# Mask first on the SP queue, engine orders rewritten, and the second token tile's projection in column halves: a cross-attention layer on eight cores

## The chip, the cores and the metric

The kernel runs on the 8 NeuronCores of one Trainium2 chip, one program on all of them, with no exchange between cores. The metric is device microseconds of the slowest core: whichever core ends last gives the time. TensorE (PE), VectorE (DVE), ScalarE (ACT), GpSimd (POOL) and SyncE (SP) each run their own list of instructions in order, and wait for each other through semaphores.

## The reference

A cross-attention block with 32 query heads and 8 key heads of 16 channels, followed by a residual and a layer norm. Per batch (4) there are 512 tokens of 512 channels and a context of 64 rows:

```python
q = hidden_state @ Wq + bq              # 512 -> 512
k = encoder_hidden_state @ Wk + bk      # 512 -> 128
v = encoder_hidden_state @ Wv + bv
scores = einsum('bkgld,bksd->bkgls', q, k) / sqrt(16) + encoder_attention_mask
attn = softmax(scores, axis=-1)
out = einsum('bkgls,bksd->bkgld', attn, v) @ Wo + bo
x = out + hidden_state
y = (x - mean(x)) * rsqrt(var(x) + 1e-6) * gamma + beta
```

## The kernel before

Each core takes 256 of the 2048 tokens (T = 256), as two token tiles of 128 (t = 0, 1). The 512 query channels are four chunks of 128 (c = 0 to 3), each with two groups of heads (q = 0, 1). PSUM has eight banks of 128 x 512: `ps_s` (four, used two per chunk in turn), `ps_y` (two, one for each token tile), `ps_o` and `ps_w`.

The order of everything is written out by hand, one list per engine. TensorE's list is: six matmuls of zeros that open banks; `spread_mask` (L257, the mask copied to all head groups through a matmul into `ps_w`); then `keys()` (L241, needs `ctx_wk`), `repeat_keys()` (L250, needs VectorE's `kt`), `queries(c)` (L293: eight f32 steps per chunk over the four 128-row parts of x, needs `wq_x_top`, `x_low`, and for c > 0 its own piece of `wq`), `values()` (L266, needs `wv`), `scores(c)` (L305), `shift(c)` (L317, subtracts row maxima that VectorE worked out), `outputs(c)` (L340, probabilities times values), `turn_outputs(c)` (L349, a transpose) and `project(c)` (L366 to L368 and L362, output projection into `ps_y`). `keep_busy(n, bank)` issues n further matmuls of zeros (L371); one stands after the mask's matmul, one after `keys()` and one after `repeat_keys()`.

`project` writes chunks 0 to 2 as three fp32r matmuls of 512 columns per tile (high times high, high times low, low times high: L366, L367, L368) and chunk 3 as one f32 matmul (L362). The residual was put into the bank before by ScalarE's `place(t)` (L445). VectorE's `measure` (L603, L605), `scale_of` (L609), `centre` (L612) and `finish` (L620) then make the layer norm, tile 0 wholly before tile 1, and SP stores tile 0 in one transfer and tile 1 in two.

Loads are all issued at the start by SP, one after another, in the order of use: `ctx_wk` (L209), `wq_x_top` (L210), `x_low` (L211), `wq[0]` (L212), `wv` (L213), the other `wq`, residual, bias, `wo`, gamma and beta. Only the mask (64 KB, 32 partitions) is issued by ScalarE (L467). No load waits for anything but its place in its queue.

Of the kernel before, what the change touches and what calls it, by code (L numbers as in the profile page):

```python
# [16 lines left out]
ALU = mybir.AluOpType  # L17
ACT = mybir.ActivationFunctionType
# [5 lines left out]
P = 128  # L24
CORES = 8
B, L, S, D = 4, 512, 64, 512
# [27 lines left out]
def cross_attention(nc, mask_s, wq_x_top, x_low, ctx_wk, wv, wq, wo, x_n, bo, gamma_beta, out):  # L54
    with ExitStack() as ctx:
        def sb(name, shape, dt=F32):
            return ctx.enter_context(nc.sbuf_tensor(name, shape, dt))
# [45 lines left out]
        o_last = sb("o_last", [P, T])  # L103
        stats = sb("stats", [P, NT, 6])
        mean_var = sb("mean_var", [P, NT, 2])
# [95 lines left out]
        def x_rows(k):  # L201
            return x_top_sb[:, k, :] if k < NK // 2 else x_low_sb[:, k - NK // 2, :]

        def rows_of(q):
            return slice(q * P // 2, (q + 1) * P // 2)

        @block.sync
        def _(sp):
            sp.dma_start(ctx_wk_raw[:], ctx_wk).then_inc(ctx_in, 16)  # L209
            sp.dma_start(wq_x_top_sb[:], wq_x_top).then_inc(x_top_in, 16)  # L210
            sp.dma_start(x_low_sb[:], x_low).then_inc(x_low_in, 16)  # L211
            sp.dma_start(wq_sb[:, 0], wq[0]).then_inc(wq_in[0], 16)  # L212
            sp.dma_start(wv_sb[:], wv).then_inc(wv_in, 16)  # L213
            for c in range(2, NC):
                sp.dma_start(wq_sb[:, c - 1], wq[c - 1]).then_inc(wq_in[c - 1], 16)
            sp.dma_start(res[:], x_n).then_inc(res_in, 16)
            sp.dma_start(bo_sb[:], bo.rearrange("(o n) -> o n", o=1).broadcast_to([P, D])).then_inc(bo_in, 16)
            for h in range(2):
                cs = slice(h * NC // 2, (h + 1) * NC // 2)
                sp.dma_start(wo_raw[:, cs, :], wo[:, cs, :]).then_inc(wo_in[h], 16)  # L220
            sp.dma_start(gamma_beta_sb[:], gamma_beta.rearrange("(o v) n -> o v n", o=1).broadcast_to([P, 2, D])).then_inc(gamma_beta_in, 16)

            sp.wait_ge(y_ready, 1)
            sp.dma_start(out[0], y[:, 0, :]).then_inc(stored[0], 16)
            for p in range(2):
                cols = slice(p * D // 2, (p + 1) * D // 2)
                sp.wait_ge(y_ready, 2 + p)
                sp.dma_start(out[1, :, cols], y[:, 1, cols]).then_inc(stored[1 + p], 16)
            for n in range(3):
                sp.wait_ge(stored[n], 16)  # L230

        @block.tensor
        def _(pe):
# [116 lines left out]

            def project(c, tiles=range(NT)):

                if c < NC - 1:
                    pe.wait_ge(wo_lo_ready, c + 1)
                    pe.wait_ge(o_lo_done, NT * (c + 1))
                for t in tiles:
                    if c == 0:
                        pe.wait_ge(placed, t + 1)
                    if c == NC - 1:
                        pe.wait_ge(wo_in[1], 16)  # L360
                        pe.wait_ge(o_last_done, t + 1)
                        mm(ps_y[:, t, :], o_last[:, t * P:(t + 1) * P], wo_raw[:, c, :], start=False, stop=True,  # L362
                           skip_group_check=True).then_inc(y_done, 1)
                        continue
                    oh, ol = (o[:, c, t * P:(t + 1) * P] for o in (o_hi, o_lo))
                    mm(ps_y[:, t, :], oh, wo_hi[:, c, :], start=False, stop=False, skip_group_check=True)  # L366
                    mm(ps_y[:, t, :], oh, wo_lo[:, c, :], start=False, stop=False, skip_group_check=True)  # L367
                    mm(ps_y[:, t, :], ol, wo_hi[:, c, :], start=False, stop=False, skip_group_check=True)  # L368

# [14 lines left out]
            spread_mask()  # L384
            keep_busy(1, ps_y[:, 0, :])
            keys()
            keep_busy(1, ps_y[:, 0, :])
            repeat_keys()
            keep_busy(1, ps_y[:, 0, :])
            queries(0)  # L390
            queries(1, (0, 1))
            scores(0)
            queries(1, (2, 3))
            values()
            queries(2, (0, 1))
            turn_values()
            scores(1)
# [4 lines left out]
            scores(2)  # L402
            outputs(0)
            scores(3)
            shift(2)
            outputs(1)
            turn_outputs(0)
            outputs(2)
            shift(3)
            project(0)  # L410
            turn_outputs(1)
            turn_outputs(2)
            for t in range(NT):
                outputs(3, tiles=(t,))
            project(1, (0,))
            turn_outputs(3, (0,))
            project(2, (0,))
            project(3, (0,))
            turn_outputs(3, (1,))
            project(1, (1,))  # L420
            project(2, (1,))
            project(3, (1,))

        @block.scalar
        def _(act):
# [16 lines left out]

            def place(t):
                act.wait_ge(res_ready, t + 1)
                go(ps_y[:, t, :], res[:, t, :], ACT.Copy).then_inc(placed, 1)  # L445

# [19 lines left out]

            act.dma_start(mask_s_sb[0:HALF, :], mask_s).then_inc(mask_in, 16)  # L467
            act.wait_ge(eps_set, 1)
# [25 lines left out]
            place_mask(3)  # L494
            wo_high(0)
            act.wait_ge(y_opened, NT)
            place(0)
            exps(2)
            o_high(0)

            act.wait_ge(k_ready, NC)
            place(1)
            wo_high(1)
            wo_high(2)
            exps(3)
            o_high(1)
            o_high(2)
            for t in range(NT):
# [3 lines left out]
        def _(dve):  # L512
# [78 lines left out]
            for c in range(1, NC - 1):  # L591
                invert_sums(c)
                divide(c)
            o_low(1)
            o_low(2)
            for t in range(NT):
                tile = slice(t, t + 1)
                invert_sums(3, tile)
                divide(3, tile)

            def measure(t):
                dve.wait_ge(y_done, t + 1)
                v.bn_stats(stats[:, t, :], ps_y[:, t, :]).then_inc(stats_done, 1)  # L603
                dve.wait_ge(stats_done, t + 1)
                v.bn_aggr(mean_var[:, t, :], stats[:, t, :]).then_inc(mean_done, 1)  # L605

# [4 lines left out]
            def centre(t):  # L611
                v.scalar_tensor_tensor(centred[:, t, :], ps_y[:, t, :], mean_var[:, t, 0:1], gamma_beta_sb[:, 0, :],  # L612
                                       ALU.subtract, ALU.mult).then_inc(centred_done, 1)

            def finish(t, pieces):
                dve.wait_ge(centred_done, t + 1)
                dve.wait_ge(rstd_done, t + 1)
# [4 lines left out]

            dve.wait_ge(gamma_beta_in, 16)
            measure(0)
            scale_of(0)
            centre(0)
            finish(0, 1)
            measure(1)
            scale_of(1)
# [106 lines left out]
```

## Time and profile before

| what | value |
|---|---|
| time, median of 3 runs | 43.77 us (43.72 to 43.79) |
| time of the profiled execution | 44.19 us |
| its span, slowest core (core 0) | 42.5 us |
| spans of the eight cores | 39.8 to 42.5 us |
| busy in core 0: PE, DVE, ACT, POOL | 33.6, 21.3, 18.8, 9.4 us |
| DMA moved per core | 5.23 MB |

The time of the profiled execution lies 1.7 us above its span. A span begins with the first instruction of a core and ends with its last.

### The profile page before, as it was taken

To read this page: it belongs to the slowest core of one execution; us is meant where nothing else is said; L and a number is where in the kernel's file an instruction comes from. 1 tells how busy PE (TensorE), PEld (TensorE's weight loads), DVE (VectorE), ACT (ScalarE), POOL (GpSimd) and SP (SyncE) were. 2 spreads that over 40 slices of the span, in tenths; PEclk is the share of its full clock that TensorE was granted. 3 is DMA by queue.
4 is the path that set the end of the run, shared out by engine and by line. 5 is a ranking of instruction groups with operands and counts; after the bars stand their busy time and mean duration, and the time that the engine had idled before them with its cause. 6 is when DMAs were issued, how large, how long until landed. Compare 5 with 4: busy or idle time off the path is not lost.

```text
span 42.5 us, 788 instructions; the slowest of 8 cores (39.8 to 42.5 us)
## 1 busy us (share of the span) xinstructions
PE 33.6 (79%) x291; PEld 22.4 (53%) x291; DVE 21.3 (50%) x59; ACT 18.8 (44%) x40; POOL 9.4 (22%) x16
## 2 busy tenths in 40 slices
PE   1994830999999999999999988999999999900000
PEld 1220300858886668758846844797788748100000
DVE  1870000024900399069602989999439119998800
ACT  0850069940022007699979964589860201000000
POOL 2570000200000000000199208304990000505000
PEclk9999999555999999999999999999999999999995
DMA  0079959998998996982000000000000000006061
GB/s 0 6 123 362 254 212 265 257 228 324 374 378 174 185 152 224 417 359 96 0 0 15 0 0 0 0 15 0 0 0 8 0 0 0 0 0 247 0 214 33
DMA packets 2211, 5.23 MB, mean 123 GB/s; under 512 B 256, under 2 KB 512, under 8 KB 2208
## 3 DMA queue, kind: packets, MB, share of 16 engines
q1 hardware_dynamic: 2160, 5.12, 41.6%
q10 hardware_dynamic: 48, 0.07, 1.0%
q8 instruction: 2, 0.03, 0.3%
q14 instruction: 1, 0.01, 0.1%
HBM read 4.66 MB, written 0.52 MB: 122 GB/s over the span
## 4 chain that ended last, share of the span: by engine, by line
PE 59%; DVE 16%; DMA 15%; issue 1%; DVEq 1%
DMA ctx_wk_raw<-ctx_wk 15%; PE ps_w L293 9%; PE ps_s L305 8%; PE ps_s L317 5%; PE ps_y L293 5%; PE ps_o L293 4%; PE ps_s L340 4%; DVE stats L603 3%; DVE centred L612 3%; DVE half_max L527 3%; DVE y L620 3%; PE ps_y L250 3%; PE ps_y L366 3%; PE ps_o L241 3%; PE ps_w L340 3%; PE ps_y L371 3%
## 5 line engine op out<-in xcount | busy, mean ns | idle before, releaser
L527 DVE TRANSPOSE_TENSOR_REDUCE half_max<-ps_s 128x16 f32<-128x512 f32 x8 | 5.2, 694 | 6.5 <-PE ps_s L305 6.5
L653 POOL TENSOR_TENSOR res<-res,bo_sb 128x512 f32<-128x512 f32 x2 | 2.5, 1266 | 13.5 <-DVE max_rows L562 13.5
L639 POOL TENSOR_TENSOR wo_lo<-wo_raw,wo_hi 128x512 fp32r<-128x512 f32 x3 | 3.8, 1277 | 4.4 <-ACT wo_hi L464 2.4
L441 ACT ACTIVATE probs<-ps_s 128x512 f32<-128x512 f32 x8 | 4.3, 597 | 0.9 <-PE ps_s L317 0.9
L305 PE MATMUL ps_s<-queries_t,k_blk 64*128 64x256 f32 x32 | 4.5, 401 | 0.0
L460 ACT ACTIVATE ps_s<-mask_sb 128x512 f32<-128x512 f32 x8 | 4.4, 604 | 0.1
L305 PEld LDWEIGHTS ps_s<-queries_t,k_blk 64*128 64x128 f32 x32 | 2.8, 186 | 1.2 <-issue 1.1
L371 PE MATMUL ps_y<-zeros 128*128 128x512 bf16 x5 | 2.6, 567 | 0.9 <-POOL zeros L641 0.9
L577 DVE TENSOR_SCALAR kt<-ps_o,ctx_wk_raw 128x64 f32<-128x64 f32 x1 | 0.3, 284 | 5.4 <-PE ps_o L241 5.4
L366 PE MATMUL ps_y<-wo_hi,o_hi 128*128 128x512 f32 x6 | 2.8, 463 | 0.0
L317 PE MATMUL ps_s<-max_rows,neg_pick 128*128 128x512 bf16 x8 | 2.4, 384 | 0.3 <-DVE max_rows L562 0.3
L430 ACT ACTIVATE queries_t<-ps_w,ctx_wk_raw 128x256 f32<-128x256 f32 x2 | 1.0, 488 | 3.5 <-PE ps_w L293 3.5
L671 POOL TENSOR_TENSOR rstd<-var_eps,neg_half 128x1 f32<-128x1 f32 x2 | 1.1, 560 | 6.2 <-DVE var_eps L609 6.2
L241 PE MATMUL ps_o<-ctx_wk_raw 128*64 128x64 f32 x16 | 1.1, 321 | 1.6 <-DMA ctx_wk_raw<-ctx_wk 1.6
L367 PE MATMUL ps_y<-wo_lo,o_hi 128*128 128x512 f32 x6 | 2.4, 398 | 0.0
L368 PE MATMUL ps_y<-wo_hi,o_lo 128*128 128x512 f32 x6 | 2.4, 392 | 0.0
L603 DVE BATCH_NORM_STATS2 stats<-ps_y 128x6 f32<-128x512 f32 x2 | 1.4, 696 | 1.8 <-PE ps_y L362 1.8
L241 PEld LDWEIGHTS ps_o<-ctx_wk_raw 128*64 128x64 f32 x16 | 0.9, 221 | 2.3 <-DMA ctx_wk_raw<-ctx_wk 2.3
L518 DVE TENSOR_TENSOR k_blk<-ps_y,ctx_wk_raw 128x256 f32<-128x256 f32 x4 | 1.4, 417 | 1.3 <-PE ps_y L250 1.3
L362 PE MATMUL ps_y<-wo_raw,o_last 128*128 128x512 f32 x4 | 2.0, 591 | 0.0
L371 PE MATMUL ps_s<-zeros 128*128 128x512 bf16 x4 | 1.9, 635 | 0.0
L484 ACT ACTIVATE vt_rep<-ps_o,ctx_wk_raw 128x256 f32<-128x256 f32 x1 | 0.5, 473 | 3.1 <-PE ps_o L266 3.1
(88 smaller groups left out, 63.6 us busy)
## 6 DMA issues: line engine op xcount, KB each, us to landing
wo_raw<-wo SPq DMA_DIRECT2D x2, 512.0 KB, 12.4
wq_sb<-wq SPq DMA_DIRECT2D x3, 256.0 KB, 8.8
wq_x_top_sb<-wq_x_top SPq DMA_DIRECT2D x1, 512.0 KB, 7.3
res<-x_n SPq DMA_DIRECT2D x1, 512.0 KB, 9.6
gamma_beta_sb<-gamma_beta SPq DMA_DIRECT2D x1, 512.0 KB, 13.1
ctx_wk_raw<-ctx_wk SPq DMA_DIRECT2D x1, 392.0 KB, 6.5
x_low_sb<-x_low SPq DMA_DIRECT2D x1, 256.0 KB, 7.5
wv_sb<-wv SPq DMA_DIRECT2D x1, 256.0 KB, 8.6
```

The lines of the kernel that those rows point to most:

```text
L241: last = mm(ps_o[side, 0:S], ctx_wk_sb[:, k, S + side.start:S + side.stop], ctx_wk_sb[:, k, 0:S], start=k == 0, stop=k == NK - 1)
L293: last = mm(query_bank(c)[:, 0:T], weights[:, k, :], x_rows(k), start=k == 0 and c != 1, stop=k == NK - 1, skip_group_check=True)
L305: last = mm(ps_s[:, c % 2, q, half * T:(half + 1) * T], k_blk[r, c, half, :], queries_t[r, c, :], start=False, stop=half == 1, skip_group_ ...
L317: mm(ps_s[:, c % 2, q, :].rearrange("p (h n) -> p h n", h=2), neg_pick[:, q, :], rows, start=False, stop=True, skip_group_check=True).then ...
L340: last = mm(bank[side, at:at + GRP * VW], probs[:, c, q, half, t * P + side.start:t * P + side.stop], v_blk[:, QPC * c + q, half].rearrang ...
L366: mm(ps_y[:, t, :], oh, wo_hi[:, c, :], start=False, stop=False, skip_group_check=True)
L371: return mm(bank, zeros[:, 0:1].broadcast_to([P, P]), zeros[:, 0:1].broadcast_to([P, D]), start=True, stop=True, skip_group_check=True)
L441: go(probs[:, c, q].rearrange("p h n -> p (h n)"), ps_s[:, c % 2, q, :], ACT.Exp).then_inc(exp_done, 1)
L460: go(ps_s[:, c % 2, q, :], mask_sb[:], ACT.Copy).then_inc(mask_placed, 1)
L527: v.tensor_reduce(half_max[:, q], ps_s[:, c % 2, q, :].rearrange("p (h n r) -> p h n r", h=2, r=BLK), AX.X, ALU.max, apply_transpose=True) ...
L603: v.bn_stats(stats[:, t, :], ps_y[:, t, :]).then_inc(stats_done, 1)
L639: gp.tensor_tensor(wo_lo[:, c, :], wo_raw[:, c, :], wo_hi[:, c, :].bitcast(F32), ALU.subtract).then_inc(wo_lo_ready, 1)
```

## The change

The mask is loaded by SP, ahead of all else, and no longer by ScalarE; on SP `wv` and `wq[0]` change places. TensorE's list is rewritten in several places. The second token tile's output lives in two banks of 256 used columns each (`ps_y[:, 1]` and `ps_s[:, 1, 0]`), is projected by column halves, and its statistics, its centring and its residual are done half by half. ScalarE's and VectorE's lists follow.

```diff
+        def y_pieces(t):
+            if t == 0:
+                return ((ps_y[:, 0, :], slice(0, D)),)
+            return ((ps_y[:, 1, 0:D // 2], slice(0, D // 2)), (ps_s[:, 1, 0, 0:D // 2], slice(D // 2, D)))
...
+            sp.dma_start(mask_s_sb[0:HALF, :], mask_s).then_inc(mask_in, 16)
             sp.dma_start(ctx_wk_raw[:], ctx_wk).then_inc(ctx_in, 16)
             sp.dma_start(wq_x_top_sb[:], wq_x_top).then_inc(x_top_in, 16)
             sp.dma_start(x_low_sb[:], x_low).then_inc(x_low_in, 16)
+            sp.dma_start(wv_sb[:], wv).then_inc(wv_in, 16)
             sp.dma_start(wq_sb[:, 0], wq[0]).then_inc(wq_in[0], 16)
-            sp.dma_start(wv_sb[:], wv).then_inc(wv_in, 16)
...
+            def project(c, t, piece=0):
+
+                bank, cols = y_pieces(t)[piece]
+                pe.wait_ge(placed, 1 + t + piece)
...
+                mm(bank, oh, wo_hi[:, c, cols], start=False, stop=False, skip_group_check=True)
+                mm(bank, oh, wo_lo[:, c, cols], start=False, stop=False, skip_group_check=True)
+                mm(bank, ol, wo_hi[:, c, cols], start=False, stop=False, skip_group_check=True)
...
             spread_mask()
-            keep_busy(1, ps_y[:, 0, :])
+            keep_busy(3, ps_y[:, 0, :])
             keys()
             keep_busy(1, ps_y[:, 0, :])
             repeat_keys()
-            keep_busy(1, ps_y[:, 0, :])
             queries(0)
-            queries(1, (0, 1))
+            values()
             scores(0)
-            queries(1, (2, 3))
-            values()
+            queries(1)
+            turn_values()
             queries(2, (0, 1))
-            turn_values()
...
             outputs(0)
+            outputs(1, (0,))
             scores(3)
             shift(2)
-            outputs(1)
+            outputs(1, (1,))
...
-            act.dma_start(mask_s_sb[0:HALF, :], mask_s).then_inc(mask_in, 16)
...
-            wo_high(0)
             act.wait_ge(y_opened, NT)
             place(0)
+            wo_high(0)
             exps(2)
+            wo_high(1)
             o_high(0)
+            wo_high(2)
             act.wait_ge(k_ready, NC)
             place(1)
-            wo_high(1)
-            wo_high(2)
             exps(3)
             o_high(1)
+
+            act.wait_ge(exp_done, QPC * NC - 1)
+            place(1, 1)
             o_high(2)
...
+            def measure(t, piece=0):
+                dve.wait_ge(y_done, 1 + t + piece)
+                v.bn_stats(stats[:, t + piece, :], y_pieces(t)[piece][0]).then_inc(stats_done, 1)
...
             def centre(t):
+                for bank, cols in y_pieces(t):
+                    v.scalar_tensor_tensor(centred[:, t, cols], bank, mean_var[:, t, 0:1], gamma_beta_sb[:, 0, cols],
+                                           ALU.subtract, ALU.mult).then_inc(centred_done, 1)
```

TensorE's list from the mask's matmul to the second chunk's scores, first of before. A row is a line of the kernel, the operation, what it writes and reads, and how many stand in a row.

```order
L257 MATMUL ps_w<-mask_s_sb,mask_pick 128x512
L371 MATMUL ps_y<-zeros 128x512
L241 MATMUL ps_o<-ctx_wk_raw 64x64 x8
L371 MATMUL ps_y<-zeros 128x512
L250 MATMUL ps_y<-kt,pick 64x64 x8
L371 MATMUL ps_y<-zeros 128x512
L293 MATMUL ps_w<-wq_x_top_sb 128x256 x2
L293 MATMUL ps_w<-x_low_sb,wq_x_top_sb 128x256 x2
L293 MATMUL ps_y<-wq_x_top_sb,wq_sb 128x256 x2
L305 MATMUL ps_s<-queries_t,k_blk 128x256 x4
L293 MATMUL ps_y<-x_low_sb,wq_sb 128x256 x2
L266 MATMUL ps_o<-ctx_wk_raw,wv_sb 64x64 x8
```

The same stretch of the changed kernel:

```order
L263 MATMUL ps_w<-mask_s_sb,mask_pick 128x512
L375 MATMUL ps_y<-zeros 128x512 x3
L247 MATMUL ps_o<-ctx_wk_raw 64x64 x8
L375 MATMUL ps_y<-zeros 128x512
L256 MATMUL ps_y<-kt,pick 64x64 x8
L299 MATMUL ps_w<-wq_x_top_sb 128x256 x2
L299 MATMUL ps_w<-x_low_sb,wq_x_top_sb 128x256 x2
L272 MATMUL ps_o<-ctx_wk_raw,wv_sb 64x64 x8
L311 MATMUL ps_s<-queries_t,k_blk 128x256 x4
L299 MATMUL ps_y<-wq_x_top_sb,wq_sb 128x256 x2
L299 MATMUL ps_y<-x_low_sb,wq_sb 128x256 x2
```

Two zero matmuls moved in ahead of the keys, one behind `repeat_keys` is gone, and the values (which need `wv`) stand where the first half of the second chunk's queries (which need `wq[0]`) stood.

TensorE's list at the end, from the last chunk's outputs to the last matmul of tile 0 (the fp32r and f32 matmuls that write 128x512), of before:

```order
L340 MATMUL ps_o<-v_blk,probs 64x68 x8
L340 MATMUL ps_s<-v_blk,probs 64x68 x8
L366 MATMUL ps_y<-wo_hi,o_hi 128x512
L367 MATMUL ps_y<-wo_lo,o_hi 128x512
L368 MATMUL ps_y<-wo_hi,o_lo 128x512
L349 MATMUL ps_o<-ident,o_norm 128x128
L366 MATMUL ps_y<-wo_hi,o_hi 128x512
L367 MATMUL ps_y<-wo_lo,o_hi 128x512
L368 MATMUL ps_y<-wo_hi,o_lo 128x512
L362 MATMUL ps_y<-wo_raw,o_last 128x512
```

Of the changed kernel, from the same place to the first rows of the second half of tile 1 (128x256 into `ps_s`):

```order
L346 MATMUL ps_o<-v_blk,probs 64x68 x8
L370 MATMUL ps_y<-wo_hi,o_hi 128x512
L371 MATMUL ps_y<-wo_lo,o_hi 128x512
L372 MATMUL ps_y<-wo_hi,o_lo 128x512
L346 MATMUL ps_s<-v_blk,probs 64x68 x8
L355 MATMUL ps_o<-ident,o_norm 128x128
L370 MATMUL ps_y<-wo_hi,o_hi 128x512
L371 MATMUL ps_y<-wo_lo,o_hi 128x512
L372 MATMUL ps_y<-wo_hi,o_lo 128x512
L364 MATMUL ps_y<-wo_raw,o_last 128x512
L370 MATMUL ps_s<-wo_hi,o_hi 128x256
L371 MATMUL ps_s<-wo_lo,o_hi 128x256
```

The second tile's outputs moved behind the first tile's projection of chunk 1, and half of tile 1's projection of chunk 0 moved behind the last matmul of tile 0.

## Rows read from the trace of the kernel before

**Rows 1.** Spans and mean granted TensorE clock, three of eight cores.
```profile
core 0: 42.5 us, clock 0.948
core 1: 41.0 us, clock 0.980
...
core 3: 41.9 us, clock 0.979
```

**Rows 2.** Timeline, core 0: start, us, engine, line, tile, [idle before, releaser].
```profile
4.39 1.13 PE L257 MATMUL ps_w<-mask_s_sb,mask_pick 128*128 128x512 f32 x2 [0.70 <-DMA mask_s_sb<-mask_s]
...
7.35 1.12 PE L241 MATMUL ps_o<-ctx_wk_raw 128*64 128x64 f32 x16 [1.62 <-DMA ctx_wk_raw<-ctx_wk]
```

**Rows 3.** One stretch of core 0: busy time per engine, granted clock, DMA share, GB/s.
```profile
7.30:10.70 3.40, 3.33 (x35) 2.54 (x36) 0.80 (x3) 1.72 (x5) 0.30 (x1) 0.50 0.97 269
```

**Rows 4.** Chain that ended last, core 3: start, us, what.
```profile
4.92 2.08 PE ps_w L257 x2
...
7.42 1.05 PE ps_o L241 x16
...
10.19 1.73 PE ps_w L293 x8
```

**Rows 5.** Chain that ended last, core 4.
```profile
3.69 2.00 PE ps_w L257 x2
5.69 0.22 PE ps_y L371
```

**Rows 6.** Timeline, core 6, keys and repeated keys.
```profile
6.72 0.69 PE L241 MATMUL ps_o<-ctx_wk_raw 128*64 128x64 f32 x16 [0.91 <-DMA ctx_wk_raw<-ctx_wk]
...
7.96 0.69 PE L250 MATMUL ps_y<-kt,pick 128*64 128x64 f32 x16 [0.23 <-DVE kt L577]
```

**Rows 7.** Timeline, core 1, queries of chunk 1.
```profile
10.69 1.13 PE L293 MATMUL ps_y<-wq_x_top_sb,wq_sb 128*128 128x256 f32 x4 [0.96 <-DMA wq_sb<-wq]
```

**Rows 8.** Line 212 (the first wq) on core 7: issue, and time to landing.
```profile
L212 SPq DMA_DIRECT2D wq_sb<-wq x1: 429/429/429, 2.2 to 2.2; - x1
...
DMA to landing us min/median/max: 8.8/8.8/8.8
```

**Rows 9.** Chain that ended last, core 0, scores and last chunk's outputs.
```profile
13.35 1.06 PE ps_s L305 x8
...
31.15 0.62 PE ps_o L340 x16
31.77 0.47 PE ps_s L340 x16
32.25 0.42 PE ps_y L366
32.67 0.23 PE ps_y L367
```

**Rows 10.** Timeline, core 0, from the last row maxima to the statistics of tile 1.
```profile
28.15 0.45 DVE L562 STREAM_TRANSPOSE max_rows<-max_cols 128x256 bf16<-128x256 bf16 x1
28.71 0.61 PE L317 MATMUL ps_s<-max_rows,neg_pick 128*128 128x512 bf16 x2
...
36.15 1.02 PE L362 MATMUL ps_y<-wo_raw,o_last 128*128 128x512 f32 x2
37.44 0.69 DVE L603 BATCH_NORM_STATS2 stats<-ps_y 128x6 f32<-128x512 f32 x1
```

**Rows 11.** Groups by shape, core 0: operation, count, busy us, mean ns.
```profile
L366 PEld LDWEIGHTS ps_y<-wo_hi,o_hi 128*128 128x128 f32 x6 | 1.1, 188 | 0.7 <-issue 0.5
L620 DVE SCALAR_TENSOR_TENSOR y<-centred,rstd,gamma_beta_sb 128x256 f32<-128x256 f32 x2 | 0.9, 482 | 0.1
L620 DVE SCALAR_TENSOR_TENSOR y<-centred,rstd,gamma_beta_sb 128x512 f32<-128x512 f32 x1 | 0.8, 750 | 0.1
```

**Rows 12.** DMA issues, core 0: KB each, us from issue to landing.
```profile
out<-y SPq DMA_DIRECT2D x2, 128.0 KB, 1.8
mask_s_sb<-mask_s ACTq DMA_DIRECT2D x1, 64.0 KB, 3.6
```

More of the change, by code:

```diff
@@ L103, in cross_attention @@
         o_last = sb("o_last", [P, T])
-        stats = sb("stats", [P, NT, 6])
+        stats = sb("stats", [P, NT + 1, 6])
         mean_var = sb("mean_var", [P, NT, 2])
@@ L349, in turn_outputs @@
                     nc.tensor.transpose(turned_place(c, t), o_norm[:, c, t, :], ident[:]).then_inc(o_t_done, 1)
[L351 to L368, printed above, removed]
+            def project(c, t, piece=0):
+                bank, cols = y_pieces(t)[piece]
+                pe.wait_ge(placed, 1 + t + piece)
+                if c == NC - 1:
+                    pe.wait_ge(wo_in[1], 16)
+                    pe.wait_ge(o_last_done, t + 1)
+                    mm(bank, o_last[:, t * P:(t + 1) * P], wo_raw[:, c, cols], start=False, stop=True,
+                       skip_group_check=True).then_inc(y_done, 1)
+                    return
+                pe.wait_ge(wo_lo_ready, c + 1)
+                pe.wait_ge(o_lo_done, NT * (c + 1))
+                oh, ol = (o[:, c, t * P:(t + 1) * P] for o in (o_hi, o_lo))
+                mm(bank, oh, wo_hi[:, c, cols], start=False, stop=False, skip_group_check=True)
+                mm(bank, oh, wo_lo[:, c, cols], start=False, stop=False, skip_group_check=True)
+                mm(bank, ol, wo_hi[:, c, cols], start=False, stop=False, skip_group_check=True)
             def zero_bank(bank):
@@ L409, in _ @@
             shift(3)
-            project(0)
+            project(0, 0)
             turn_outputs(1)
+            project(0, 1, 0)
             turn_outputs(2)
-            for t in range(NT):
-                outputs(3, tiles=(t,))
-            project(1, (0,))
+            outputs(3, tiles=(0,))
+            project(1, 0)
+            outputs(3, tiles=(1,))
             turn_outputs(3, (0,))
-            project(2, (0,))
-            project(3, (0,))
+            project(2, 0)
+            project(3, 0)
+            project(0, 1, 1)
             turn_outputs(3, (1,))
-            project(1, (1,))
-            project(2, (1,))
-            project(3, (1,))
+            for piece in range(2):
+                project(1, 1, piece)
+                project(2, 1, piece)
+                project(3, 1, piece)
         @block.scalar
@@ L441, in exps, with place @@
                     go(probs[:, c, q].rearrange("p h n -> p (h n)"), ps_s[:, c % 2, q, :], ACT.Exp).then_inc(exp_done, 1)
-            def place(t):
+            def place(t, piece=0):
                 act.wait_ge(res_ready, t + 1)
-                go(ps_y[:, t, :], res[:, t, :], ACT.Copy).then_inc(placed, 1)
+                bank, cols = y_pieces(t)[piece]
+                go(bank, res[:, t, cols], ACT.Copy).then_inc(placed, 1)
             def o_high(c):
@@ L594, in _, with combine @@
             o_low(1)
+            invert_sums(3, slice(0, 1))
+            divide(3, slice(0, 1))
             o_low(2)
[L596 to L605, printed above, removed]
+            invert_sums(3, slice(1, 2))
+            divide(3, slice(1, 2))
+            def measure(t, piece=0):
+                dve.wait_ge(y_done, 1 + t + piece)
+                v.bn_stats(stats[:, t + piece, :], y_pieces(t)[piece][0]).then_inc(stats_done, 1)
+            def combine(t):
+                n = 1 + t
+                dve.wait_ge(stats_done, t + n)
+                v.bn_aggr(mean_var[:, t, :], stats[:, t:t + n, :].rearrange("p n s -> p (n s)")).then_inc(mean_done, 1)
             def scale_of(t):
@@ L611, in centre @@
             def centre(t):
-                v.scalar_tensor_tensor(centred[:, t, :], ps_y[:, t, :], mean_var[:, t, 0:1], gamma_beta_sb[:, 0, :],
-                                       ALU.subtract, ALU.mult).then_inc(centred_done, 1)
+                for bank, cols in y_pieces(t):
+                    v.scalar_tensor_tensor(centred[:, t, cols], bank, mean_var[:, t, 0:1], gamma_beta_sb[:, 0, cols],
+                                           ALU.subtract, ALU.mult).then_inc(centred_done, 1)
             def finish(t, pieces):
-                dve.wait_ge(centred_done, t + 1)
+                dve.wait_ge(centred_done, 1 if t == 0 else 3)
                 dve.wait_ge(rstd_done, t + 1)
@@ L624, in _ @@
             measure(0)
+            combine(0)
             scale_of(0)
@@ L627, in _ @@
             finish(0, 1)
-            measure(1)
+            measure(1, 0)
+            measure(1, 1)
+            combine(1)
             scale_of(1)
```

## The prediction

> **What bounds the kernel now.** I read the spans first: 41.0 to 42.5 us on the cores shown [rows 1], the same program on each, so something before the common part differs. Next the chain that ended last, core by core. From the first `queries(0)` on TensorE hardly pauses: core 3 begins it at 10.19 and ends at 41.9, 31.7 us later [rows 1, 4]; core 0, at 42.5, must have begun near 10.8. What sets the time is when the slowest core gets to `queries(0)`, then 31.7 us.
>
> Three things hold that start up. (a) The mask: it lands 3.6 us after its issue on core 0 [rows 12]. The opening zeros end at 3.69 (core 4, which does not wait) [rows 5]; core 0 begins the mask's matmul at 4.39, core 3 at 4.92 [rows 2, 4]. (b) `ctx_wk`: on core 0 TensorE sits idle 1.62 us and begins the keys at 7.35 [rows 2]. (c) TensorE's pace: behind that idle time the granted clock is 0.50, the 1.2 GHz level, from 7.3 to 10.7 [rows 3]; the keys take 1.12 us there, 0.69 on core 6, where the idle time was 0.91 [rows 2, 6]. Core 3, late with the mask, takes 1.05 for them [rows 4]. A fourth lies in wait: on core 1 TensorE had its first queries done and stood 0.96 us until `wq[0]` came, at 10.65 [rows 7]; on core 7 that transfer lands at 2.2 + 8.8 = 11.0 [rows 8]. From core 1's 10.69 to its end are 30.3 us [rows 1, 7].
>
> **The start, worked out.** Mask at SP's head: nothing of its own core is ahead of it. From below I take the store of 128 KB, 1.8 us, from above 3.6 [rows 12]; issued at 0.8 it lands between 2.6 and 4.4, and I take 2.8, near the store, since the queue is empty. Then its matmul begins at 3.69 everywhere and ends at 5.69 (2.00 us), and three zeros of 0.22 [rows 5] end at 6.35. `ctx_wk` is issued one issue later, 0.43 us (the length of an issue [rows 8]); its bytes then share with no mask, so its landing moves by 0 to 0.43. Keys 0.69, `kt` until the next matmul 0.55, repeated keys 0.69 [rows 6]: queries begin 1.93 after the keys. The second zero sits in the wait for `kt`; the third, behind the repeated keys, is gone (0.3 at full clock, taken as in 1.93).
>
> Core 0: keys at 7.35 to 7.8, queries at 9.3 to 9.7 instead of 10.8. Core 3: its keys waited for the mask's matmul (4.92 + 2.08 [rows 4]), so `ctx_wk` came no later than 7.42; queries at 9.35 at the latest, not 10.19. No core can begin before 6.35 + 1.93 = 8.28.
>
> Then the fourth transfer. Behind `queries(0)` (1.73) now stand the values, which need `wv`, in the SP place that `wq[0]` had. Bytes ahead are the same 64 KB of mask included; from 0 to 0.43 later again, and I take 0.2, as DMA is busy throughout (share 0.97 [rows 3]). So core 7 cannot pass 11.0 + 0.2, core 1 10.65 + 0.2; with 30.3 behind: 41.5 and 41.1. Core 0 gives 9.5 + 31.7 = 41.2. The slowest is then near 41.5 instead of 42.5: **-1.0 us**, now bound by a transfer (range -0.6 to -1.2). Swapping values and queries moves equal work: nothing.
>
> The Trainium skill (DMA: Bandwidth & Descriptors, Issuing engines are not separate DMA queues) says that transfers run on the same 16 DMA engines whoever issues them, and that another issuer saves only issuing time. By it the mask's move buys nothing and costs SP one issue. What the trace shows is a mask of 64 KB that takes twice as long as a store of 128 KB [rows 12], in the company of `ctx_wk`; the place in the queue, not the issuer, is what I count on.
>
> **The middle.** Eight of chunk 1's output matmuls go ahead of `scores(3)`. But the last maxima are ready at 28.60 whatever TensorE does, and `shift(3)` starts at 28.71 [rows 10]: at most -0.1.
>
> **The tail.** VectorE's tile 0 follows tile 0's last matmul, and tile 1's statistics start when it is done with tile 0 (37.44), not when TensorE is (36.15 + 1.02 = 37.17) [rows 10]. So two things count: when tile 0 is done, and VectorE's own work for tile 1. Tile 0's path loses three steps of 0.23 [rows 9] and gets three halves. A half-width step: 0.12 if the weight load hides (256 columns are half of 0.23), 0.19 if it is the load's own 188 ns [rows 11]; the scores, whose loads also stand at about 0.19 each, go at 1.06 / 8 = 0.13 [rows 9], so I take 0.12. That is -0.35. The burst of outputs is cut in two: entering costs 0.62 - 0.47 = 0.15, leaving 0.42 - 0.23 = 0.19 [rows 9]: +0.3. Net 0. VectorE's halves: y in two takes 2 x 482 against 750 ns, but they overlap when queued; centring and statistics each pay the fixed part once more, at most 0.21 and by overlap about half that: +0.2 for both. TensorE behind tile 0 has one half-block more and fifteen half steps, ending about 2.8 us after it, and VectorE wants the last half some 3.0 after it: cover of 0.2. Tail: **+0.1** (0 to +0.3), and if a half step were 0.19, fifteen times 0.07 is +1.05, less the cover: +0.85.
>
> The skill (TensorE: Matmul & The Clock Gate, LDWEIGHTS) puts a load of 128 columns at columns over 1.2 GHz; an estimate from it is 0.107 us, just what 256 columns take to stream. By it the halves go at the lower pace and the tail is as above; the 188 ns of the row would be latency, not rate.
>
> ScalarE: the mask's issue leaves its list (it started with a table load beside it: nothing), one 256-column residual copy is added before `exps(3)` and one after, and one full copy and one conversion leave that place: no later than before. POOL and the two new waits on `placed` follow ScalarE.
>
> **Sum.** -1.0 - 0.05 + 0.1 = -0.95 on the profiled execution's 44.19 (span 42.5 and 1.7 around it), so 43.25. That execution lies 0.42 above the median of 43.77, by a badly placed core 0, which the new start trims; from the median I take two thirds: about **43.1**.
>
> **Rivals.** A measurement here tells 0.2% (0.09 us) from nothing.
> 1. Forecast: the start gains, then a landing binds. 43.1, itself 42.7 to 43.5. Chance 0.60.
> 2. More: transfers not later at all, the worst core at 41.0 to 41.2. Only core 0 and core 7 [rows 8] speak for the present limit. 42.5. Chance 0.15.
> 3. The start gains, but halves are paced by weight loads (188 ns [rows 11]), +0.85: 43.9. For it: the loads' length; against it: the scores' 0.13. Chance 0.05.
> 4. The change doesn't do what it says: the mask comes no earlier, since its bytes and those of `ctx_wk` share the DMA either way and still take 3.6 us [rows 12], and all of SP's transfers come 0.43 later, so core 7 ends at 41.7 and late cores keep their slow keys: 43.7 to 43.8, no change. Chance 0.10.
> 5. Slower, by one mechanism: `ctx_wk` 0.43 later on a core like core 0. TensorE has then waited from 6.35 (or 5.5, if its mask's matmul takes 1.13 [rows 2]) to 7.8, between the 0.91 that kept the clock and the 1.62 that lost it [rows 2, 6]. If it is lost: keys 1.12, 0.55, repeated keys 1.12, queries at 10.6, then 31.7: 42.3, and 1.7 with the tail: 44.1. It decides if most executions have such a core, with `ctx_wk` behind 7.5. Against it: two zeros more cover 0.44. Chance 0.10.
>
> The 8-in-10 range is 42.5 to 43.8, leaving out the ends of 2, 3 and 5. Faster by over 0.2%: cases 1, 2 and a third of 4, 0.78; same: the rest of 4 and a little of 3, 0.07; slower: 0.15.
>
> **What would show it.** In the new profile: the mask's matmul at 3.7 on every core; keys at 0.69 at a granted clock of 1.00; TensorE waiting for `wv` before the values on the slowest core, near 11; `shift(3)` tied to the maxima; half-width steps of 0.12; statistics of the last half without a wait. Wrong it would be if the slowest core shows 0.50 after the keys' wait, or if its statistics wait for TensorE.

## The result, and the profile after

The changed kernel takes 42.35 us (median of 4 runs, 42.17 to 42.58); the kernel before took 43.78 beside it on the same chip (4 runs, 43.72 to 43.80). The ratio is 0.968, 95% interval 0.963 to 0.973: 1.43 us faster, where 0.67 was forecast, and below the range. Times and ratios here and below are of undisturbed executions alone; the traces of `b_mask_first`, `b_mask_swap`, `b_swap_only`, `a_wq0_own` and `a_whole_tile` are of executions in which the cores of one die ran over 1% longer.

The profiled execution took 42.58 us with a span of 40.9. First its eight cores, to hold against [rows 1]: span, mean granted TensorE clock.

```profile
core 0: 40.5 us, clock 0.997
core 1: 40.5 us, clock 0.972
core 2: 40.9 us, clock 0.975
core 3: 40.6 us, clock 0.963
core 4: 40.5 us, clock 0.960
core 5: 40.3 us, clock 0.978
core 6: 40.2 us, clock 0.988
core 7: 40.0 us, clock 0.993
```

The cores lay between 39.8 and 42.5; now they lie between 40.0 and 40.9. The fastest core has not become faster, and the late ones are gone. That is the shape of a gain at the start: what differed from core to core went away. The common part behind it is nearly as long as it was, but not for the same reasons, as the runs below show.

The mask's transfer on core 2, which answers to [rows 12] (KB, us to landing), and the transfer in fourth place, `wv`, which answers to [rows 8]:

```profile
wv_sb<-wv SPq DMA_DIRECT2D x1, 256.0 KB, 7.6
mask_s_sb<-mask_s SPq DMA_DIRECT2D x1, 64.0 KB, 1.8
```

```profile
L218 SPq DMA_DIRECT2D wv_sb<-wv x1: 432/432/432, 2.6 to 2.6; - x1
...
DMA to landing us min/median/max: 7.6/7.6/7.6
```

The mask takes 1.8 us on this core, as a store of 128 KB did in [rows 12], and up to 2.2 on the others. Read on every core, it lands at 2.6 to 3.0 us instead of 3.7 to 4.9. The fourth transfer lands at 2.6 + 7.6 = 10.2 on core 2, the latest of the eight (8.9 to 10.2, mean 9.5). Before, `wq[0]` in that place landed at 8.5 to 11.0, mean 9.9.

TensorE's timeline on core 3, which was the late core of [rows 4]:

```profile
3.48 1.92 PE L263 MATMUL ps_w<-mask_s_sb,mask_pick 128*128 128x512 f32 x2
5.19 1.49 PE L375 MATMUL ps_y<-zeros 128*128 128x512 bf16 x3
6.61 0.82 PE L247 MATMUL ps_o<-ctx_wk_raw 128*64 128x64 f32 x16
...
7.98 0.69 PE L256 MATMUL ps_y<-kt,pick 128*64 128x64 f32 x16 [0.24 <-DVE kt L586]
8.60 1.13 PE L299 MATMUL ps_w<-wq_x_top_sb 128*128 128x256 f32 x4
```

The mask's matmul follows the opening zeros without a wait, and on all eight cores it begins at 3.48 in this view (3.69 in the chain, where a piece starts when the one before it ends). On this core TensorE has no idle time above 0.24; cores 1, 2, 5 and 6 wait 0.4 to 0.9 for `wq_x_top`. Keys take 0.82 here and 0.69 on the others, where [rows 2, 4] had 1.12 and 1.05. Where the mask's matmul takes its full 1.9 us, as here, the three zeros end at 6.6, and the keys wait for them and not for `ctx_wk` (landed at 4.5 on this core).

The chain that ended last, now on core 2: start, us, what.

```profile
1.70 7.08 DMA wq_x_top_sb<-wq_x_top
8.78 0.14 issue
8.91 1.96 PE ps_w L299 x8
10.88 0.62 PE ps_o L272 x16
...
26.42 0.46 DVE max_rows L571
26.92 0.60 PE ps_s L323 x2
```

The chain starts with `wq_x_top`, third in SP's queue, which lands at 8.8 on this core; the prediction had no term for it. `queries(0)` begins at 8.91, the latest of the eight cores (7.93 to 8.91), where before they ran from 8.08 to 10.69. The values start at 10.88, when the queries are done; `wv` had landed 0.7 earlier. From `queries(0)` to the end of the span are 32.0 us. `shift(3)` still starts behind the last maxima, as in [rows 10]: the gain of the start came through to the end, less about 0.2.

TensorE's and VectorE's timeline of core 0 at the end:

```profile
34.11 0.28 PE L372 MATMUL ps_s<-wo_hi,o_lo 128*128 128x256 f32 x1
...
34.59 0.60 PE L364 MATMUL ps_s<-wo_raw,o_last 128*128 128x256 f32 x2
35.04 0.43 DVE L612 BATCH_NORM_STATS2 stats<-ps_y 128x6 f32<-128x256 f32 x1
35.38 0.42 DVE L612 BATCH_NORM_STATS2 stats<-ps_s 128x6 f32<-128x256 f32 x1
```

TensorE ends its last half at 34.59 + 0.60 = 35.19, and VectorE takes it at 35.38: a cover of 0.2. Two statistics of 256 columns occupy 35.04 to 35.80, 0.76 where one of 512 took 0.69 [rows 10].

### The profile page after: what moved, and what is told of

The parts are those of the page before. It is cut to its first block, busy times and chain, and to the rows that moved or that the text cites. A ratio compares the mean times of both kernels' runs of the same rounds, so it can differ in the third digit from the quotient of the medians.

```text
span 40.9 us, 821 instructions; the slowest of 8 cores (40.0 to 40.9 us)
## 1 busy us (share of the span) xinstructions
PE 33.1 (81%) x303; PEld 22.7 (56%) x303; DVE 21.7 (53%) x61; ACT 19.0 (47%) x41; POOL 9.4 (23%) x16
## 4 chain that ended last, share of the span: by engine, by line
PE 45%; DVE 24%; DMA 17%; issue 3%; SPq 2%; DVEq 1%
DMA wq_x_top_sb<-wq_x_top 17%; PE ps_w L299 9%; PE ps_s L311 8%; DVE half_max L536 6%; PE ps_y L299 5%; PE ps_o L299 4%; PE ps_s L323 4%; DVE centred L625 4%; DVE stats L612 3%; DVE y L633 3%; PE ps_y L370 3%; PE ps_y L364 2%; PE ps_y L372 2%; PE ps_y L371 2%; PE ps_o L346 2%
## 5 line engine op out<-in xcount | busy, mean ns | idle before, releaser
L370 PE MATMUL ps_y<-wo_hi,o_hi 128*128 128x512 f32 (+1 forms) x6 | 2.5, 410 | 0.0
L372 PE MATMUL ps_y<-wo_hi,o_lo 128*128 128x512 f32 (+1 forms) x6 | 2.0, 339 | 0.0
L371 PE MATMUL ps_y<-wo_lo,o_hi 128*128 128x512 f32 (+1 forms) x6 | 2.0, 338 | 0.0
L477 ACT ACTIVATE mask_sb<-ps_w 128x512 f32<-128x512 f32 x1 | 0.6, 597 | 2.8 <-PE ps_w L263 2.8
L471 ACT ACTIVATE wo_hi<-wo_raw 128x512 fp32r<-128x512 f32 x3 | 1.9, 636 | 0.0
L346 PEld LDWEIGHTS ps_s<-v_blk,probs 128*64 128x64 f32 x48 | 1.6, 137 | 0.6 <-issue 0.4
L346 PE MATMUL ps_o<-v_blk,probs 128*64 128x68 f32 x48 | 1.9, 227 | 0.0
L346 PE MATMUL ps_s<-v_blk,probs 128*64 128x68 f32 x48 | 1.9, 227 | 0.0
```

The costliest lines, as they stand in the source:

```text
L346: last = mm(bank[side, at:at + GRP * VW], probs[:, c, q, half, t * P + side.start:t * P + side.stop], v_blk[:, QPC * c + q, half].rearrang ...
L370: mm(bank, oh, wo_hi[:, c, cols], start=False, stop=False, skip_group_check=True)
L371: mm(bank, oh, wo_lo[:, c, cols], start=False, stop=False, skip_group_check=True)
L372: mm(bank, ol, wo_hi[:, c, cols], start=False, stop=False, skip_group_check=True)
```

## The experiments

The theory after the result: (1) the head start of the mask removes the late start and the lost pace, (2) the swap of `wv` and `wq[0]` removes the next bound, (3) middle and tail give nothing. Its rivals: the queue the mask stands on matters, not the time; the swap is idle, as the prediction had it; the tail gives something. All ratios are to the kernel before, run on the same chip.

### The mask's place

The changed kernel with the mask on ScalarE's queue again:

```diff
-            sp.dma_start(mask_s_sb[0:HALF, :], mask_s).then_inc(mask_in, 16)
+            act.dma_start(mask_s_sb[0:HALF, :], mask_s).then_inc(mask_in, 16)
```

> The changed kernel, with the mask issued by ScalarE again. Theory A: the whole gain of the mask's place goes, ctx_wk and the fourth transfer land late again on some cores (6 to 7.3, and near 11), time 43.4 to 43.9. Theory B: only the mask's delay comes back, partly covered by the three zeros: 42.8 to 43.2. Theory C: 42.3 to 42.6.

Measured: 44.25 to 44.39 us, ratio 1.029 (1.014 to 1.044). Its slowest core, 3 (chain):

```profile
0.79 3.64 DMA mask_s_sb<-mask_s
...
4.47 2.07 PE ps_w L262 x2
6.54 1.28 PE ps_y L374 x3
7.82 1.05 PE ps_o L246 x16
...
9.44 0.99 PE ps_y L255 x16
10.43 1.92 PE ps_w L298 x8
```

This one line is worth more than the whole gain, and more than the 43.4 to 43.9 that were expected. The mask is 3.6 us under way, its matmul starts 0.8 late, then three zeros run in full before the keys, and these go at the slow pace: queries at 10.43. The three zeros presuppose an early mask.

The kernel before with the mask at SP's head alone:

```diff
+            sp.dma_start(mask_s_sb[0:HALF, :], mask_s).then_inc(mask_in, 16)
             sp.dma_start(ctx_wk_raw[:], ctx_wk).then_inc(ctx_in, 16)
...
-            act.dma_start(mask_s_sb[0:HALF, :], mask_s).then_inc(mask_in, 16)
```

> The kernel before, with one line moved: the mask is issued by SP ahead of all else instead of by ScalarE. Theory A (the mask on a second queue held up the transfers beside it; at the head of one queue it lands at 2.7 and everything behind it lands sooner than before): queries(0) of the slowest core begins at 8.9 to 9.2 instead of 10.2 to 10.8, the fourth transfer lands by 10.2 on all cores, time 42.3 to 42.6. Theory B (my prediction's: landings stay as they were, only the mask's matmul is earlier): the fourth transfer still binds near 11.0 to 11.2, time 43.0 to 43.3. Theory C (the gain comes from TensorE's new order and its zeros, not from the mask): 43.5 to 43.8.

> Same edit as the run of the mask alone (the kernel before, mask first on SP). If the landing of the fourth transfer, here wq[0] at up to 11.1, now ends the slowest core's start: its span is 11.1 + 30.3 = 41.4 and the time 43.0, ratio 0.98 to 0.985, and 0.5 above mask and swap together. If the mask alone is the whole gain: 42.4.

Measured: 0.990 (0.967 to 1.013), and on another chip 0.982 (0.973 to 0.991), median 42.70 against 43.60. The first is not told apart from no change. In its trace core 3, where `wq[0]` lands at 11.1, is the slowest, as forecast; in the second trace `wq[0]` lands at 10.5 at the latest, and the chain of the slowest core, 0, starts with `x_low`, which lands at 9.9.

Head start or queue? The kernel before, mask still on ScalarE's queue, but SP's first issue held back to 1.25 us:

```diff
+            sp.wait_ge(zeroed, 1)
             sp.dma_start(ctx_wk_raw[:], ctx_wk).then_inc(ctx_in, 16)
...
             v.memset(eps[:], EPS).then_inc(eps_set, 1)
+            v.memset(max_cols[:], 0.0).then_inc(zeroed, 1)
...
-            v.memset(max_cols[:], 0.0).then_inc(zeroed, 1)
```

> The kernel before with the mask still on ScalarE's queue at 0.79, but SP's first issue held back to about 1.25 (it waits for a memset of VectorE), so that the mask has its 0.43 us ahead of ctx_wk, on a second queue. If the head start is what helps: mask lands by 2.8, ctx_wk by 6, time 42.3 to 42.7. If the second queue itself does the harm: mask about 3.5 or later on some cores, ctx_wk up to 7, time 43.6 to 44.1.

Measured: 0.990 (0.983 to 0.997), median 43.37, a smaller gain than the 42.3 to 42.7 expected, and level with the mask first on SP. The mask lands at 2.6 to 3.0, `ctx_wk` at 4.7 to 5.9. The chain of its slowest core, 7:

```profile
2.62 8.43 DMA wq_sb<-wq
11.09 1.13 PE ps_y L294 x4
```

So for the mask's landing the queue does not matter, and the head start of 0.4 us does. The Trainium skill (DMA: Bandwidth & Descriptors, Issuing engines are not separate DMA queues) says that all issuers feed the same DMA engines; the trace agrees: the same landing of the mask, 2.6 to 3.0, from either. What then binds on this core is `wq[0]`, as forecast.

The mask on SP, but second:

```diff
             sp.dma_start(ctx_wk_raw[:], ctx_wk).then_inc(ctx_in, 16)
+            sp.dma_start(mask_s_sb[0:HALF, :], mask_s).then_inc(mask_in, 16)
...
-            act.dma_start(mask_s_sb[0:HALF, :], mask_s).then_inc(mask_in, 16)
```

> The kernel before with the mask on SP's queue, but behind ctx_wk. If one queue is what helps: ctx_wk lands by 5 on all cores, the mask soon after it at 4.5 to 5, the mask's matmul starts near 5, and the time is 43.2 to 43.8 with the fourth transfer by 10.2. If being first is what helps: ctx_wk is late again on some cores (6 to 7), the mask with it, time 44.5 or more.

Measured: 1.012 (1.002 to 1.023). The chain of core 1, span 42.6:

```profile
1.24 4.46 DMA mask_s_sb<-mask_s
5.75 2.08 PE ps_w L258 x2
...
8.25 1.05 PE ps_o L242 x16
```

Behind 392 KB the 64 KB take 4.46 us here (3.3 to 4.5 over the cores), and TensorE's keys go at the slow pace again.

### The swap of values and queries

The changed kernel with the old order of `wq[0]` and `wv` on SP, and of queries and values on TensorE:

```diff
-            sp.dma_start(wv_sb[:], wv).then_inc(wv_in, 16)
             sp.dma_start(wq_sb[:, 0], wq[0]).then_inc(wq_in[0], 16)
+            sp.dma_start(wv_sb[:], wv).then_inc(wv_in, 16)
...
             queries(0)
+            queries(1, (0, 1))
+            scores(0)
+            queries(1, (2, 3))
             values()
-            scores(0)
-            queries(1)
+            queries(2, (0, 1))
             turn_values()
-            queries(2, (0, 1))
```

> The changed kernel with wq[0] ahead of wv on SP, and chunk 1's first half of queries ahead of scores(0), as before. Equal work in another order, so the same time within 0.1: 42.25 to 42.45. If the fourth transfer bound (prediction), no change either; if scores(0) is bound by ScalarE's copy of the queries, the values covering it less than the queries, this is 0.05 to 0.1 faster.

Measured: 0.986 (0.981 to 0.991), median 43.16 over 11 runs, where 42.25 to 42.45 was expected. The chain of its slowest core, 4, span 41.5:

```profile
2.65 8.45 DMA wq_sb<-wq
11.13 1.13 PE ps_y L299 x4
12.26 1.06 PE ps_s L311 x8
13.33 1.06 PE ps_y L299 x4
14.39 0.62 PE ps_o L272 x16
15.01 1.06 PE ps_w L299 x4
```

This is the prediction's own picture: `wq[0]` lands at 11.1, 30.4 us follow, the span is 41.5, and the time 43.16. But it is the picture of a kernel that the prediction was not made for. A repeat of the changed kernel, beside other kernels:

> The changed kernel once more, beside the other three on one chip, as their measure: 42.2 to 42.5.

Measured: 0.975 (0.970 to 0.981), median 42.68 over 5 runs. Against it `a_no_swap` is 0.5 us slower, against the first measurement 0.8. Here two cores do wait for `wv`. The chain of one of them, core 1, span 40.7:

```profile
10.51 0.69 PE ps_o L272 x16
11.20 1.06 PE ps_s L311 x8
12.26 1.92 PE ps_y L299 x8
...
14.41 0.86 PE ps_w L299 x4
```

Held against the chain above, this shows a gain that needs no transfer to be earlier. The work is the same, twelve query steps and the values, but not the time: 1.13 + 1.06 + 1.06 + 0.62 = 3.87 us in the old order, 0.69 + 1.92 + 0.86 = 3.47 in the new. Four query steps take 0.86 when they follow other query steps, and 1.06 when they follow scores or values. The new order keeps them together. So from the start of what needs the fourth transfer to `shift(3)` there pass 16.45 us in the old order (11.13 to 27.58) and 16.06 in the new (10.51 to 26.57). On a core that does not wait, the old order's first group follows `queries(0)` and takes 0.86 too, and the difference is 0.1 to 0.2. Scores and values work on tiles of 64*128 and 128*64, query steps, shifts, transposes and zeros on 128*128; what of that makes the next group longer, no run here shows.

The swap put into the kernel before, by itself and with the mask first (the swap's edit as above, in reverse):

> The kernel before with the swap alone (wv ahead of wq[0] on SP, values ahead of scores(0)), the mask still on ScalarE. The slowest cores of before start their queries at 10.2 to 10.8, behind a late mask or a late ctx_wk, when wq[0] has landed by 10.6 or 11.0: nothing to gain there, 43.6 to 43.9. If the fourth transfer had bound the slowest core in most executions of before, it gains on its own: 43.2 or less.

> The kernel before with two things only: the mask first on SP, and wv ahead of wq[0] on SP with the values ahead of scores(0) on TensorE. Old zeros, middle and tail. If these two are the whole gain (the mask's 1.2 us of cold or idle TensorE, and a fourth transfer that is needed 1.7 us later): 42.2 to 42.5, level with the changed kernel. If the three zeros are needed as well: 42.6 to 42.9.

> Same edit as the run of mask and swap before (the kernel before with the mask first on SP, and wv with the values ahead of wq[0] and the queries of chunk 1), for more executions. If mask and swap are the whole gain: 42.2 to 42.6, ratio 0.965 to 0.972. If the zeros are needed: 42.7 or more.

Measured: the swap alone 0.993 (0.989 to 0.997), spans still up to 41.6, chain through a mask that lands at 4.2 and slow keys. No gain was expected here, as the slowest cores do not wait for the fourth transfer; about half of the 0.3 us is the order: from `queries(0)` to the end its cores take 31.60 on average, against 31.76 in the kernel before. Mask and swap: 0.970 (0.962 to 0.977), and on another chip 0.966 (0.956 to 0.975), median 41.90. There the mask alone gave 0.982. By the ratios, on some 43.7 us, the mask alone gives 0.4 to 0.8 us, the swap alone 0.3, and both 1.3 to 1.5.

Is it the place in the queue, or what stands in it? The changed kernel without the swap, `wq[0]` read from an array of its own instead of from one slice of `wq`:

```diff
-            sp.dma_start(wq_sb[:, 0], wq[0]).then_inc(wq_in[0], 16)
+            sp.dma_start(wq_sb[:, 0], wq0).then_inc(wq_in[0], 16)
...
+        "wq0": wq[1],
```

> The changed kernel without the swap, but with wq[0] as a tensor of its own in memory instead of the first part of the 768 KB wq. If where wq[0] lies is why it lands later in the fourth place (mean of eight cores 9.9 to 10.3, latest 11.0) than wv does (9.5 to 9.9, latest 10.2 to 10.7): mean 9.5 to 9.8, and the time is that of the changed kernel, ratio 0.97 to 0.976. If not, it stays at the time without the swap: ratio 0.983 to 0.99.

Measured: 0.980 (0.973 to 0.986), median 42.66 over 5 runs; `wq[0]` at 8.9 to 10.9, mean 9.8. The landing is what was expected if the array matters, the time lies between the two theories. But the question itself rests on little. In eight traces of undisturbed executions with `wv` in fourth place its mean landing over the cores is 9.5 to 10.2 and its latest 10.1 to 11.0; in five with `wq[0]` there, 9.7 to 10.3 and 10.4 to 11.0. In the trace of `b_mask_swap` `wv` lands at 11.7 on one core, and TensorE waits 1.76 us for it. That `wv` lands sooner in that place is not shown. The order's part is the one that is: from the moment the fourth transfer lets TensorE go on to the end, the three cores of `a_no_swap` that wait for it take 30.4 to 30.6 us, the two of the repeat 29.9 and 30.2.

### The zeros, and the whole start

The changed kernel with the old zeros (one before the keys, one behind the repeated keys):

```diff
-            keep_busy(3, ps_y[:, 0, :])
+            keep_busy(1, ps_y[:, 0, :])
             keys()
             keep_busy(1, ps_y[:, 0, :])
             repeat_keys()
+            keep_busy(1, ps_y[:, 0, :])
```

> The changed kernel with the zeros as before: one ahead of the keys, one behind repeat_keys. If the three zeros protect nothing any more, since ctx_wk lands by 6: between -0.1 and +0.1 on 42.35. If TensorE's idle time before the keys would cost it its clock: one core in some executions at 0.50, time 42.8 or more.

Measured: 0.981 (0.971 to 0.991). The keys take 0.83 and 1.03 on cores 1 and 5, but the time is not told apart from that of the changed kernel. The traces say why: with one zero the keys can start at 5.75 and take up to 1.12 (core 2 of `b_mask_first`, `queries(0)` at 8.28); with three they start at 6.61 and take 0.69 to 0.82 (`queries(0)` at 8.47 and 8.60 on cores 4 and 3 of the changed kernel). What the zeros save on the keys, they take themselves.

The kernel before with the whole new start (mask, swap, zeros), middle and tail as before:

> The kernel before with the whole start of the change (mask first on SP, three zeros ahead of the keys and none behind repeat_keys, wv ahead of wq[0], values ahead of scores(0)), and the old middle and tail. If the middle and tail of the change cost 0.1 to 0.3 as their traces say (31.7 us from queries(0) to the end before, 32.0 after), this is 0.1 to 0.3 faster than the changed kernel: 42.05 to 42.25. If the new middle and tail gain, it is slower than 42.35.

> Same edit as the run of the whole new start with the old middle and tail. From queries(0) to the last instruction the old parts take 18.02 + 6.13 + 5.24 = 29.4 us and the new ones 17.99 + 6.20 + 5.42 = 29.6, so this should be 0.2 faster than the changed kernel (ratio 0.9679 and 0.9754 to before in its two runs): ratio 0.963 to 0.970. If the new tail gives something that the chain does not show: 0.972 or more.

Measured: 0.985 (0.970 to 1.000), and on another chip 0.970 (0.964 to 0.977), median 42.29. As far as these intervals tell, the start alone gives the whole gain. That it is 0.1 to 0.3 faster than the changed kernel, as expected, the times do not show; the trace does: from `shift(3)` to the end 13.8 us, against 14.0.

### The tail

The changed kernel with tile 1 in one bank and one piece again (the first line of the edit; placing, projecting, statistics and centring follow it):

```diff
-            return ((ps_y[:, 1, 0:D // 2], slice(0, D // 2)), (ps_s[:, 1, 0, 0:D // 2], slice(D // 2, D)))
+            return ((ps_y[:, 1, :], slice(0, D)),)
```

> The changed kernel with tile 1 whole again: one bank, one projection of 512 columns for each step, whole statistics and centring; the order of TensorE otherwise as changed. Saves VectorE 0.2 us of split instructions for tile 1, and puts three steps of 0.23 instead of three of 0.12 ahead of tile 0's end (+0.35). If both are right: +0.15, so 42.45 to 42.55. If VectorE's halves cost nothing: +0.35, 42.7. If the weight loads had paced the halves: faster, 42.1.

Measured: 0.989 (0.982 to 0.996), median 42.67, and so slower than the changed kernel by the ratios (0.968 and 0.975), though on this chip the kernel before took only 43.29 beside it, and the medians, 42.67 and 42.68, do not differ. From `shift(3)` to the statistics of tile 0 its cores take 6.54 on average, where the changed kernel takes 6.20; from there to VectorE's end 5.24, where it takes 5.41. The halves cost VectorE 0.18 and save TensorE 0.34 ahead of tile 0, since only half of chunk 0 of tile 1 stands there.

The changed kernel with that half, too, behind tile 0:

```diff
-            project(0, 1, 0)
...
+            project(0, 1, 0)
             project(0, 1, 1)
```

> The changed kernel, with both halves of tile 1's chunk 0 projected behind tile 0's last matmul (before: one half ahead of turn_outputs(2)). Tile 0's path loses three half steps of 0.12 (-0.36), less 0.1 to 0.15 of new waits (tile 1's o_norm before turn_outputs(2), o_lo before project(1, 0)); TensorE then ends tile 1 0.15 after VectorE wants its last half. Expected -0.1 (42.25), between -0.2 and 0.05. If VectorE's wait for the last half is what decides: +0.1.

Measured: 0.977 (0.972 to 0.982), median 42.78: no gain. The end of the chain of core 0:

```profile
35.70 0.45 PE ps_s L364 x2
36.17 0.44 DVE stats L612
```

The last half's statistics follow TensorE's last matmul (36.15) at once: three more half steps behind tile 0, about 0.36 us, use up the cover of 0.2, and VectorE waits. My expectation of a gain missed this; the cover was a number of the prediction.

## Why the prediction was wrong

**Direction, rivals, mechanism.** The start gains and the tail gives a little back. The mask's matmul stands at 3.7 on every core, keys take 0.69 (0.82 on core 3), no stretch at 0.50 follows the keys, `shift(3)` is tied to the maxima, a half step takes 0.12 (four of them from 34.11 to 34.59 on core 0). Rivals 3 and 4 fell: no halves paced by the loads, and a mask that does come earlier. Of rival 5 nothing is seen: `ctx_wk` lands at 6.0 at the latest here instead of 7.3; in the repeat core 0 waits 1.49 us for it, until 6.9, and its keys still take 0.69. What happened is rival 2, with a chance of 0.15 and 42.5 us; it named 41.0 to 41.2 for the worst core, which measured 40.9. Its reason, transfers that come no later, is part of it; the order of the queries, which it did not name, is the other.

**The step that failed** is "Then the fourth transfer", with its "core 7 cannot pass 11.0 + 0.2, core 1 10.65 + 0.2", "with 30.3 behind", and its "Swapping values and queries moves equal work: nothing". Both its terms were off. It has the slowest core start the work of the fourth transfer at 11.2, and 30.35 us (30.3 and the sum's 0.05 for middle and tail) from there to the end: a span of 41.55. Measured, on core 2: 10.88 and 30.0, a span of 40.9.

- When that work starts, 0.3 us earlier. `wv` landed at 8.9 to 10.2 in this execution, and no TensorE waited for it, nor for `wq[0]`, now fifth, at 10.3 to 11.7, which is needed 1.75 us later than before (0.62 + 1.13). The slowest core was held by `wq_x_top` instead, and began `queries(0)` at 8.91; the step before this one had 9.3 to 9.7 for core 0, with `ctx_wk` up to 0.43 later than before, where it came earlier. A landing of 11.0 on one core in one execution was taken as the bound of all executions. How far this part is luck of the draw stays open: in the repeat `wv` lands at 10.7 and core 1 waits 1.02 us for its own at 10.5, and its median lies 0.3 above the first measurement.
- What follows it, 0.35 us shorter. The 30.3 were read on a core that waits, in the old order (3.87 us for queries, values and queries); the new order takes 0.4 less, and the tail gives 0.2 back, where the sum had 0.05. Without the swap these 0.4 us are not saved: `a_no_swap` takes the 30.4 that were forecast.

That `a_no_swap` measured 43.16, beside the forecast of 43.1, is in part chance: the same order in `a_wq0_own` measured 42.66.

**Equal work was not equal time.** The step counted instructions. The twelve query steps take 3.25 us when they are split by scores and values and the first waits, and 2.78 when eight of them stand together. The expectation of `a_no_swap` made the same mistake once more, though the trace of before had the answer. The chain of its core 1, the core of [rows 7]:

```profile
12.88 1.06 PE ps_y L293 x4
13.95 0.61 PE ps_o L266 x16
14.56 1.06 PE ps_w L293 x4
...
18.30 1.73 PE ps_o L293 x8
```

Four steps take 1.06 behind the scores and behind the values, and eight take 1.73 behind other query steps.

**Tail.** The terms of the prediction add up to +0.15 to +0.2, and its sum entered +0.1; measured is +0.2. From `queries(0)` to the end the cores took 31.8 us on average before and 32.0 after. Up to `shift(3)` the two are level (17.96 and 18.00): the new order takes 0.1 to 0.2 less there, but `queries(0)`, now behind the repeated keys and not behind a zero, takes 1.9 instead of 1.73. They are level, too, from there to the statistics of tile 0 (6.2 and 6.2, the prediction's "Net 0"); VectorE's end takes 0.2 longer. The half step at 0.12 was the right end of a range up to 0.19: the scores' row was nearer than the length of the load. The Trainium skill (TensorE: Matmul & The Clock Gate, LDWEIGHTS) puts a load at its columns over 1.2 GHz, an estimate of 0.107 for 128 columns. The trace has 188 to 189 ns for each load and a step every 0.12, so the loads overlap; the row of a single load is longer than the page's figure, the pace of the steps is near it.

**The scale.** In the two profiled executions 1.61 us went, against 0.95 in the sum. "From the median I take two thirds" of the sum allowed 0.15 for an after less badly placed; the profiled execution lay 0.23 above its median. That adds 0.08 to the miss of 0.75; the rest is the step above.

**What stays open.** Whether `wv` lands sooner than `wq[0]` in the same place at all, and how much of the earlier start would come again; why query steps take longer behind scores and values; and whether the kernel before with mask and swap alone (0.966 and 0.970) beats the changed one (0.968 and 0.975). The intervals overlap.

## What to carry to other kernels

Where several cores run one program and the slowest counts, first look at the latest landing on every core, and count the gain as the collapse of the late ones. One execution shows eight landings of each transfer, and the next may have others: a bound on the time wants the latest landing of several. When an order changes, ask of each moved piece which transfer it needs and how much later it now asks for it, and read from the rows what each piece takes behind its new neighbour: equal work is not equal time. A small operand that opens a long chain belongs ahead of the big ones, by one issue.

## What the runs showed of the hardware

A transfer of 64 KB that is issued 0.43 us ahead of one of 392 KB lands after 1.8 to 2.2 us in the changed kernel; issued at the same time, from another queue, it takes 2.9 to 4.1, and behind it 3.3 to 4.5. The big one behind it does not suffer: it lands at 4.2 to 7.3 us in the kernel before, and at 4.3 to 6.0 and 4.2 to 6.8 in the two traces of the changed one.

Four f32 query steps of 256 columns take 0.86 us behind other query steps, and 1.06 behind scores or values, in both kernels. Behind a wait they take 1.13.

TensorE's pace and the granted clock's column can disagree at the start. Core 7 of the kernel before, timeline and then one stretch:

```profile
4.21 2.08 PE L257 MATMUL ps_w<-mask_s_sb,mask_pick 128*128 128x512 f32 x2 [0.52 <-DMA mask_s_sb<-mask_s]
...
6.64 1.12 PE L241 MATMUL ps_o<-ctx_wk_raw 128*64 128x64 f32 x16
```

```profile
7.00:9.00 2.00, 1.98 (x31) 1.39 (x29) 0.28 (x1) 1.99 (x4) 0.00 (x0) 1.00 0.54 152
```

Its keys take 1.12, as on core 0 at a granted clock of 0.50 [rows 2, 3], though the column shows 1.00 here. Such early stretches are read by the length of a known instruction (0.69 or 1.12 for the keys), not by the column. TensorE had waited 0.52 for the mask before that, but the wait is not needed for it. Core 2 of `b_mask_first` has no idle time before its keys:

```profile
5.75 1.12 PE L242 MATMUL ps_o<-ctx_wk_raw 128*64 128x64 f32 x16
...
7.43 0.69 PE L251 MATMUL ps_y<-kt,pick 128*64 128x64 f32 x16 [0.23 <-DVE kt L577]
```

The repeated keys, the same 16 matmuls in shape, take 0.69 there. So TensorE's early work goes at the slower pace and changes to the faster one while it is busy: near 6.9 on this core, and only behind 9.4 on core 3 of `a_mask_on_act`, whose mask came late and whose repeated keys take 0.99. Where three zeros stand ahead of keys that start at 6.6, these take 0.69 to 0.82.
